# A gated recurrent layer with attention and channel-mixing products: key and gate weights as scaled fp16 pairs on chip

### Which function is being tuned?

```python
def step(h, xs):                                  # 128 steps in sequence
    xzt, xrt, xht = xs
    z = sigmoid(xzt + h @ U_z + vz)
    r = sigmoid(xrt + h @ U_r + vr)
    hh = tanh(xht + r * h @ U + vh)
    h_new = (1.0 - z) * h + z * hh

x = x + block_cumsum(gru(cond, x) @ W.T + bias)   # attention product, blocks of 512
y = ((x * ys) @ weight) * d                       # the "cond" product
y_prev = y one time step earlier, zeros first
xr = mu_r * y + (1.0 - mu_r) * y_prev
xk = mu_k * y + (1.0 - mu_k) * y_prev
r = sigmoid(xr @ W_r)                             # "gate"
k_act = square(relu(xk @ W_k))                    # "key"
x = x + r * (k_act @ W_v)                         # "value"
```

### What does the change do?

`key` and `gate` leave the streamed weights: they are split once into scaled fp16 pairs and stay on chip. The four weights still streamed (`w_r`, `w_z`, `cond`, `value`) take turns in one place, `stream`. The activations xk and xr become fp16 pairs; their scale, a power of two, comes from the largest magnitude of the residual so far, found in each window by VectorE, sent to DRAM and read back to all partitions, and from the largest mixing weight. The scale is undone in the activation that reads the product. In the last window the attention bias is added by ScalarE ahead of the steps.

```diff
-W16 = ["u_r", "u_z", "u_h", "attn"]
-STREAMED = ["w_r", "w_z", "cond", "key", "gate", "value"]
+W16 = ["u_r", "u_z", "u_h", "attn", "key", "gate"]
+STREAMED = ["w_r", "w_z", "cond", "value"]
...
+        stream = sb("stream", [P, KT, 2, D], F32R)
...
+        xr_parts = sb("xr_parts", [P, 2, 2, KT, N], F16)[:, 0]
...
+        xk_parts = sb("xk_parts", [P, 2, 2, KT, N], F16)[:, 0]
...
+            def spread_peak(n):
+                sp.wait_ge(peak_done, n)
+                sp.dma_start(peak_rows, peak[:, :]).then_inc(peak_out, 16)
+                sp.wait_ge(peak_out, 16 * n)
+                sp.dma_start(peaks[:, :], peak_rows.rearrange("p o -> o p").broadcast_to([P, P])).then_inc(peak_in, 16)
...
             def window(g, first=False):
                 q = g - 1
+                spread_peak(peak_count(q))
...
                 for j in range(KT):
                     sp.wait_ge(acc["value"], tiles(q, j))
-                    load_split("w_z", HOME["w_z"], j)
+                    load_split("w_r", j)
                 for m in range(KT):
                     store_out(q, m)
                 for j in range(KT):
                     sp.wait_ge(acc["rproj"], tiles(g + 1, j))
-                    load_split("cond", HOME["cond"], j)
+                    load_split("w_z", j)
                 for m in range(KT):
                     load_res(g, m)
                 for j in range(KT):
                     sp.wait_ge(acc["zproj"], tiles(g + 1, j))
-                    load_split("key", HOME["key"], j)
+                    load_split("cond", j)
...
-                    mm = passes(ps[m][:, :], cols_of(homes[HOME["key"]]), b_parts, k, m, k == 0, k == KT - 1)
+                    mm = passes(ps[m][:, :], half_columns("key"), xk_parts, k, m, k == 0, k == KT - 1)
...
-                by_rows("gate", rows_of(homes[HOME["gate"]]), x_parts, m, ks)
+                by_rows("gate", half_columns("gate"), xr_parts, m, ks)
...
+            def scaled_hi(dst, ready, done, q, m):
+                act.wait_ge(mix_ready, q + 1)
+                act.wait_ge(ready, tiles(q, m))
+                act.mul(dst[:, 0, m], raw[:, m], mix_scale[:, 0:1]).then_inc(done, 1)
...
+            def scaled_lo(dst, hi, done, q, m):
+                dve.wait_ge(hi, tiles(q, m))
+                dve.scalar_tensor_tensor(dst[:, 1, m], raw[:, m], mix_scale[:, 0:1], dst[:, 0, m], ALU.mult, ALU.subtract)\
+                    .then_inc(done, 1)
...
+            def style_peak(q):
+
+                dve.wait_ge(x2_done, tiles(q, KT - 1))
+                dve.tensor_reduce(peak[:, :], x2.rearrange("p k n -> p (k n)"), AX_X, ALU.max,
+                                  apply_absolute_value=True).then_inc(peak_done, 1)
...
+            def mix_bound(n, count, i):
+
+                dve.wait_ge(peak_in, 16 * count)
+                dve.tensor_reduce(peak_now[:, :], peaks[:, :], AX_X, ALU.max).then_inc(run_step, 1)
+                dve.wait_ge(run_step, 4 * n + 2)
+                dve.tensor_tensor(peak_run[:, :], peak_run[:, :], peak_now[:, :], ALU.max).then_inc(run_step, 1)
+                dve.wait_ge(run_step, 4 * n + 3)
+                dve.tensor_scalar(peak_pow[:, :].bitcast(U32), peak_run[:, :].bitcast(U32), EXPONENT, None,
+                                  ALU.bitwise_and).then_inc(run_step, 1)
+                dve.wait_ge(run_step, 4 * n + 4)
+                dve.reciprocal(peak_rec[:, :], peak_pow[:, :]).then_inc(run_step, 1)
+                dve.tensor_scalar(mix_unscale[:, i], mix_back[:, :], peak_pow[:, 0:1], None, ALU.mult)
+                dve.wait_ge(run_step, 4 * n + 5)
+                dve.tensor_scalar(mix_scale[:, i:i + 1], peak_rec[:, :], mix_top[:, 0:1], None, ALU.mult)\
+                    .then_inc(mix_ready, 1)
+                dve.wait_ge(mix_ready, n + 1)
...
                 update(g, 0)
+                if first:
+                    largest("key")
+                    largest("gate")
                 style(q, 0)
...
                 lo_xs(q, 3)
+                style_peak(q)
                 if first:
-                    lo_weight("key")
+                    scale("key")
                 for m in range(KT):
                     take_hproj(g, m)
                 dve.wait_ge(taken["hproj"], tiles(g, KT - 1))
                 new_state(g, 0)
+                if first:
+                    scale("gate")
+                    lo_scaled("key")
+                    mix_weights()
+                mix_bound(q, peak_count(q), 0)
                 take_cond(q, 0)
...
                 last_lo_xs_step()
+                last_peak_of(1)
                 for m in range(KT):
                     last_mix_gate(0, m)
                     if m > 0:
                         last_lo_xr(0, m - 1)
                 last_lo_xr(0, KT - 1)
+                mix_bound(WINDOWS, last_peak(1), 2)
```

More of the change, by code:

```diff
@@ L35 @@
            "attn": 2, "gate": 4, "key": 3, "cond": 1, "value": 4}
-HOME = {"w_h": 2, "w_r": 0, "w_z": 1, "cond": 0, "key": 1, "gate": 0, "value": 1}
+HOME = {"w_h": 2, "w_r": 0, "w_z": 1, "cond": 0, "value": 0}
+KEY, GATE = W16.index("key"), W16.index("gate")
+ROOT_D = 32.0
+MIX_TOP = 2.0 ** 15 / (4.0 * ROOT_D)
 SPLIT_ORDER = ["w_z", "w_h", "w_r", "u_r", "u_z", "u_h", "attn", "cond", "key", "gate", "value"]
@@ L57, in psum @@
             return ctx.enter_context(nc.psum_tensor(name, shape, F32))
+        peak_rows = nc.dram_tensor("peak_rows", (P, 1), F32, kind="Internal").ap()
         kept_split = {n: nc.dram_tensor("kept_" + n, (P, KT, 2 * D), F32, kind="Internal").ap() for n in STREAMED}
-        homes = [sb(f"home{i}", [P, KT, 2, D], F32R) for i in range(3)]
-        wt = {n: sb("w_" + n, [P, 2, KT, D], F16) for n in W16}
-        x_parts = sb("x_parts", [P, 2, KT, N], F32R)
+        stream = sb("stream", [P, KT, 2, D], F32R)
+        with nc.sbuf_tensor("home_z", [P, KT, 2, D], F32R) as home_z:
+            pass
+        wt = {n: sb("w_" + n, [P, 2, KT, D], F16) for n in ("key", "gate")}
+        homes = [stream, home_z, sb("home_h", [P, KT, 2, D], F32R)]
+        wt.update({n: sb("w_" + n, [P, 2, KT, D], F16) for n in W16 if n not in wt})
+        with nc.sbuf_tensor("x_parts", [P, 2, KT, N], F32R) as x_parts:
+            pass
+        xr_parts = sb("xr_parts", [P, 2, 2, KT, N], F16)[:, 0]
         with nc.sbuf_tensor("stage_ab", [P, 4, KT, D], F32) as stage_ab:
             pass
-        a_parts = sb("a_parts", [P, 2, KT, N], F32R)
-        b_parts = sb("b_parts", [P, 2, KT, N], F32R)
+        with nc.sbuf_tensor("a_parts", [P, 2, KT, N], F32R) as a_parts:
+            pass
+        last_xk_parts = sb("last_xk_parts", [P, 2, 2, KT, N], F16)[:, 0]
+        with nc.sbuf_tensor("b_parts", [P, 2, KT, N], F32R) as b_parts:
+            pass
+        xk_parts = sb("xk_parts", [P, 2, 2, KT, N], F16)[:, 0]
         stage_c = sb("stage_c", [P, KT, D])
@@ L103, in gru_ffn_kernel @@
         share = sb("share", [P, P])
+        peak = sb("peak", [P, 1])
+        half_peak = sb("half_peak", [P, KT])
+        peaks = sb("peaks", [P, P])
+        peak_now = sb("peak_now", [P, 1])
+        peak_run = sb("peak_run", [P, 1])
+        peak_pow = sb("peak_pow", [P, 1])
+        peak_rec = sb("peak_rec", [P, 1])
+        mu_pow = sb("mu_pow", [P, 1])
+        mix_top = sb("mix_top", [P, 1])
+        mix_back = sb("mix_back", [P, 2])
+        mix_scale = sb("mix_scale", [P, 3])
+        mix_unscale = sb("mix_unscale", [P, 3, 2])
         zero = sb("zero", [P, 1])
@@ L124, in gru_ffn_kernel @@
         split_stored = {n: sem("stored_" + n) for n in STREAMED}
-        home_in = [[sem(f"home_in{i}_{j}") for j in range(KT)] for i in range(3)]
-        key_used = sem("key_used")
+        stream_in = [sem(f"stream_in{j}") for j in range(KT)]
+        peak_done, peak_out, peak_in = sem("peak_done"), sem("peak_out"), sem("peak_in")
+        half_done, mu_step, run_step, mix_ready = sem("half_done"), sem("mu_step"), sem("run_step"), sem("mix_ready")
+        att_biased = sem("att_biased")
         cleared = sem("cleared")
@@ L249, in piece_of, with half_columns, peak_count, last_peak @@
         def piece_of(name, wp, k):
[L251 to L254, removed]
+            return homes[HOME[name]][:, :, wp].rearrange("p m (k n) -> p k m n", k=KT)[:, k]
         def as_piece(name, a, k):
-            return a[:, k] if name in BY_COLS else a[:, k].rearrange("p (m n) -> p m n", m=KT)
+            return a[:, k].rearrange("p (m n) -> p m n", m=KT)
+        def half_columns(name):
+            return lambda wp, k, m: wt[name][:, wp, k, m * P:(m + 1) * P]
         def loads(name, q):
-            return 3 * q + {"cond": -1, "key": -1, "gate": 0, "value": 0, "rproj": 1, "zproj": 1}[name]
+            return 4 * q + {"cond": -1, "value": 0, "rproj": 1, "zproj": 2}[name]
+        MU_PEAK = 1
+        def peak_count(q):
+            return MU_PEAK + 1 + q
+        def last_peak(h):
+            return peak_count(WINDOWS - 1) + h
         block = ctx.enter_context(nc.Block())
```

(141 more changed lines are left out.)

77 lines of the change are left out of this document (44 added, 33 removed).

### What does the profiler show before the change?

The page is one execution under the profiler, slowest core; times in us unless marked ns, Lnnn a source line. Parts: engine busy times, 40 slices in busy tenths (PEclk is TensorE's granted clock), DMA queues, the critical chain, the costliest instruction groups (busy, mean ns, idle before and its releaser), DMA issues.

```text
span 1999.3 us, 57745 instructions
## 1 busy us (share of the span) xinstructions
PE 1983.0 (99%) x25248; PEld 1646.1 (82%) x25248; DVE 1255.6 (63%) x2230; ACT 570.1 (29%) x1122; POOL 454.6 (23%) x454
## 2 busy tenths in 40 slices
PE   8999999999999999999999999999999999999999
PEld 8878878787887878878788787887878888787898
DVE  6867566475665656656565664756647576575665
ACT  4334132141322323223131231413314132131324
POOL 0213204032140311304122040320403204031142
PEclk9999999999999999999999999999999999999999
DMA  7222724345252442524436244351434525345332
GB/s 298 107 107 84 256 65 159 106 138 169 75 169 96 143 154 91 179 87 134 146 103 194 67 140 133 123 193 62 153 113 129 182 68 166 100 141 183 107 112 80
DMA packets 82726, 265.69 MB, mean 133 GB/s; under 512 B 9297, under 2 KB 10449, under 8 KB 80082
## 3 DMA queue, kind: packets, MB, share of 16 engines
q1 hardware_dynamic: 82514, 262.32, 40.1%
HBM read 232.93 MB, written 29.36 MB: 131 GB/s over the span
## 4 chain that ended last, share of the span: by engine, by line
PE 92%; DVE 5%; ACT 1%; issue 1%; DMA 0%; SPq 0%; DVEq 0%; ACTq 0%
PE ps L398 23%; PE ps L400 22%; PE ps L399 21%; PE ps_r L405 9%; PE ps_c L405 9%; PE ps_z L405 8%; DVE hist L1334 1%; PE ps_last L405 0%; DVE work L1331 0%; DVE yy L1418 0%; DVE work L1303 0%; PE ps_z L724 0%; DVE home L1481 0%; DVE raw L1406 0%; DMA stage_ab<-raw_c_z 0%
## 5 line engine op out<-in xcount | busy, mean ns | idle before, releaser
L398 PE MATMUL ps<-x_parts,home 128*128 128x512 f32 (+1 forms) x1088 | 421.8, 388 | 1.3 <-DVE home L1481 1.2
L400 PE MATMUL ps<-x_parts,home 128*128 128x512 f32 (+1 forms) x1088 | 412.5, 379 | 0.0
L399 PE MATMUL ps<-x_parts,home 128*128 128x512 f32 (+1 forms) x1088 | 411.1, 378 | 0.0
L1223 POOL TENSOR_TENSOR work<-work 128x256 f32<-128x256 f32 x127 | 103.4, 814 | 1273.2 <-ACT work L817 1273.2
L817 ACT ACTIVATE work<-work 128x256 f32<-128x256 f32 x254 | 106.0, 417 | 728.7 <-DVE work L1303 728.7
L400 PEld LDWEIGHTS ps<-x_parts,home 128*128 128x128 f32 x1088 | 205.9, 189 | 39.1
L398 PEld LDWEIGHTS ps<-x_parts,home 128*128 128x128 f32 x1088 | 206.3, 190 | 35.7 <-DVE home L1481 1.7
L399 PEld LDWEIGHTS ps<-x_parts,home 128*128 128x128 f32 x1088 | 206.5, 190 | 35.0
L405 PEld LDWEIGHTS ps_r<-hist,w_u_r 128*128 128x128 f16 x6096 | 184.9, 98 | 38.1 <-issue 27.7
L405 PEld LDWEIGHTS ps_c<-rh_parts,w_u_h 128*128 128x128 f16 x6096 | 186.3, 98 | 32.5 <-issue 26.9
L398 PE MATMUL ps<-a_parts,home 128*128 128x512 f32 (+1 forms) x512 | 204.1, 399 | 0.4 <-DVE yy L1688 0.3
(11 more groups left out here) (143 smaller groups left out, 3018.5 us busy)
## 6 DMA issues: line engine op xcount, KB each, us to landing
home<-kept_cond SPq DMA_DIRECT2D x60, 512.0 KB, 4.6
home<-kept_key SPq DMA_DIRECT2D x60, 512.0 KB, 4.7
home<-kept_gate SPq DMA_DIRECT2D x60, 512.0 KB, 3.9
home<-kept_value SPq DMA_DIRECT2D x60, 512.0 KB, 3.9
home<-kept_w_r SPq DMA_DIRECT2D x56, 512.0 KB, 4.2
home<-kept_w_z SPq DMA_DIRECT2D x56, 512.0 KB, 4.0
raw<-x SPq DMA_DIRECT2D x64, 256.0 KB, 4.3
x<-x SPq DMA_DIRECT2D x60, 256.0 KB, 5.5
```

The source lines that it names most:

```text
L398: pe.matmul(ps_tile, w(0, k, m), data[:, 0, k], start=first, stop=False, **group)
L399: pe.matmul(ps_tile, w(0, k, m), data[:, 1, k], start=False, stop=False, **group)
L400: return pe.matmul(ps_tile, w(1, k, m), data[:, 0, k], start=False, stop=last, **group)
L1223: pool.tensor_tensor(kept, zg, state, ALU.mult).then_inc(zh_done, 1)
```

### What were the times without the change?

| what | before |
|---|---|
| median of 3 runs | 2002.51 us (2001.4 to 2003.78) |
| the profiled execution: time, span | 2001.15 us, 1999.3 us |
| VectorE busy | 1255.6 us, 63% |
| ScalarE busy | 570.1 us, 29% |
| DMA | 265.69 MB, 133 GB/s on the mean |
| granted TensorE clock | 1.0 |

### What happened to the run time?

New time over old: 1.0175, so slower.

The change made the kernel slower: 2037.41 us (2035.63 to 2041.7, 4 runs) against 2003.14 us for the kernel before, run beside it; ratio 1.0175, 95% interval 1.0162 to 1.0187. I had forecast 1977 us.

A forecast was written before the change was run, and what follows sets the result against it. TensorE, busy 1983.0 us (99% of the span), was taken as the bound. Pace 15.6, crossings about 12.5 and the end 2 us made about 30 us; less 5 us of stalls, 25 us: 1977 us, range 1967 to 1989 us.

The forecast's parts named there:

- the round trip through DRAM: In each window, the largest magnitude's trip to DRAM and back would hide under the hidden projection; no duration given.
- The case that I had named for the other side: Round trip ends 4 to 5 us late, candidate product stalls over 2 us in 15 windows: about 2012 us; slower, chance 0.06.
- the slack: At the first `rh_parts`, written 1011.6 and read 1014.07: 2.5 us of slack before the reset gate's delay would matter.
- The chain of six small operations: Extra VectorE work for the scale ahead of `take_cond`, about 1 us, expected to fit in 2.5 us of slack.
- all of TensorE's quicker pace would be seen: In key and gate over 15 windows, fp16 pace gives 15.6 us and fewer crossings about 12.5 us.
- the 30 us: Gain before stalls: 15.6 us of pace, about 12.5 us of crossings, perhaps 2 us from half-width matmuls at the end.
- my 1.85: Gain in each window: 1.0 us from 96 quicker key and gate matmuls, 0.85 us from six fewer float32r crossings.
- I had allowed 3: In the first window, splitting two weights stands in VectorE's way: perhaps 3 us of stall.
- a gain of 2 us and a cost of 2 us: At the end, 192 half-width matmuls may give 2 us; the chain through VectorE costs another 2 us.
- the dropped DMA traffic: Weight loads no longer made would pay nothing, since TensorE doesn't wait for a weight.
- the single streaming place: Leaves each next streamed weight the length of three tiles of a product to arrive, expected to be enough.

### Why was the prediction wrong?

The direction was wrong. The step that failed first is the one on the new dependency, that the round trip through DRAM has the hidden projection (the `hproj` product) to hide under. I had no duration for it and took none. Measured, in the window around 1013 us, it is 7.5 us from the issue of the 512-byte store to the issue of the load, and 4.1 us for the load: 11.5 us, where VectorE reached the wait 10.0 us after the store's issue. The main cause of the slowdown is that VectorE, which works in order, stands still for this round trip: 35.4 us in all, 7.1 of them in the last stage. With only that wait taken away, and all other work kept, the kernel took 2001.1 us instead of 2037.4: 36 us, more than the whole loss of 34 us. The Trainium skill ("DMA: Bandwidth & Descriptors", section "Anatomy of one DMA — SWDGE (gpsimd) path") puts the fixed cost of a DMA issued from GpSimd at about 2 us and warns that completion can be surprisingly late when the write goes to HBM, the chip's DRAM. This store is issued from SyncE; the trace agrees with the warning, and 7.5 us for 128 rows of 4 bytes is far above that figure.

The wait is 36 of the 60 us between the forecast of 1977 us and the measured 2037.4. Another 12 us are the rest of the scale's work (2001.1 us against 1989.3 with none of it in the windows), and 12 us are missing even then (1989.3 against 1977).

The case that I had named for the other side was this very wait, with a chance of 0.06 for slower, and with 35 us as its price. That the price came so close to the measured 36 us was luck: I had put VectorE's wait at 4 to 5 us, where it was 1.5 in the window around 1013 us, and TensorE's stall at over 2 us at the first candidate product of a window, where it was 0.17 us there, and had taken the 35 us from a kernel 25 us faster than before, where without the wait it was 2 us faster.

The second failed step is the slack. I read it at one place, the first candidate product (2.5 us), and set a delay of about 1 us against it. At that place the reading held: in the changed kernel the delay was 2.7 us and TensorE waited 0.17 us. But a delay of VectorE lives on through the steps behind it, and some later products have less slack. TensorE's waits in that window of the changed kernel, at the candidate product of step 1 and the reset products of steps 2, 3 and 4 (the eight steps of a window are numbered from 0):

```profile
1029.41 1.57 PE L434 MATMUL ps_c<-rh_parts,w_u_h 128*128 128x64 f16 x48 [0.17 <-DVE rh_parts L1347]
1035.37 1.57 PE L434 MATMUL ps_r<-hist,w_u_r 128*128 128x64 f16 x48 [0.18 <-DVE hist L1369]
1047.22 1.57 PE L434 MATMUL ps_r<-hist,w_u_r 128*128 128x64 f16 x48 [0.94 <-DVE hist L1369]
1059.97 0.64 PE L434 MATMUL ps_r<-hist,w_u_r 128*128 128x64 f16 x16 [0.98 <-DVE hist L1376]
```

In the kernel before, such a narrow place is the reset product of step 4. The timelines of VectorE and of TensorE there:

```profile
1041.75 1.08 DVE L1341 TENSOR_TENSOR hist<-work,hist 128x256 f16<-128x256 f32 x1
```

```profile
1036.63 1.57 PE L405 MATMUL ps_c<-rh_parts,w_u_h 128*128 128x64 f16 x48
1042.25 1.57 PE L405 MATMUL ps_r<-hist,w_u_r 128*128 128x64 f16 x48
```

The low half of the state is ready at 1042.83; the product's 32 matmuls of the high half take 0.94 us, so it is read at 1043.19: 0.4 us of slack. The chain of six small operations (1.1 us) was sized rightly as a duration and wrongly as free: it costs 0.7 us in each window, 9 us in 13 windows (121.91 us with it and without the wait, 121.19 with neither). Of the 0.7 us, 0.5 come at the reset product of step 4 and 0.2 just ahead of that of step 3. The scale's work put on the kernel before, with float32r products as they were, cost 2.6 us in a window and 62 us in all. There the delay was 3.9 us (a wait of 2.8 and the chain), more than the 2.5 us of slack, and the first candidate product did wait, 1.4 us.

The third failed step is that all of TensorE's quicker pace would be seen. The pace itself was right. (15 windows at 1.0 us are 15.1 us and not 15.6; that is within the rounding of the 30 us.) Key and gate matmuls start 0.216 us apart as forecast. By the Trainium skill ("TensorE: Matmul & The Clock Gate", section "Wait — 56ns, not 53.3ns?") it is 215.7 ns for 512 columns at 2.4 GHz, and the trace agrees. Without the scale's work a window took 1.26 us less than before; with its 0.61 us of wait and drain at the reset product of step 4 added back, that is 1.87 us, against my 1.85. That wait is the part of the expected gain that I had not seen, 8.5 us over 14 windows. Two things use up the 0.4 us of slack. From the start of step 3's candidate product to the reset product of step 4 TensorE took 5.28 us instead of 5.62. And from the same start until the low half of the state was ready it took 6.77 us instead of 6.20: VectorE's four operations on the state took 4.15 us together instead of 3.56, beside GpSimd's squares of the key product. With the squares held back until that state was written, the wait went from step 4 and came up at step 5, and the kernel took 1991.7 us, no less than the 1989.3 with the squares where they were.

In the window before the steady ones VectorE has the two new weights' largest magnitudes to find (2.28 us each) and the weights to split. Without the scale's work TensorE waited 7.1 us in it, where it waited 1.2 in the kernel before; I had allowed 3. Net of the quicker blocks that window was 5.2 us longer. So even without any of the scale's work the kernel took 1989.3 us, 14 us faster than before, and not the 27 us that pace less that allowance gave.

For the last stage I had put a gain of 2 us and a cost of 2 us. The gain came: without the scale's work the stage took 158.5 us instead of 160.6. The cost was 12.4 us (170.9 against 158.5), of which the one wait on the round trip is 7.1. With the reduction of the residual and both DMAs kept, but neither the wait nor the chain, the stage took 164.8 us and the kernel 1996.7; 3.6 us of that stage are a wait of TensorE whose cause stays open.

Two points held. Nothing shows that the dropped DMA traffic (265.69 to 199.75 MB) paid by itself: TensorE didn't wait for weights before. And the single streaming place was enough: in the windows no wait of TensorE is put down to a weight's arrival.

### What carries over to other kernels?

Where one engine is busy for 99% of the span, a new dependency can matter more than the work saved: look for the slack of the in-order engine that it delays at every reader over the whole loop body, not only at the first. A value needed by all partitions in every iteration is dear through DRAM (11.5 us in the window shown); price such a trip by its own, smallest DMA. To put more work between issue and use, or to take the value one iteration late, would be the way out; neither was tried here. When a saving brings a bounding engine closer to its feeders, part of it can end in waits that were not there before: 0.6 of 1.9 us in a window here.

### What was unexpected of the hardware?

A store of 128 rows of 4 bytes to DRAM took 6.7 to 7.9 us from its issue to the next dependent issue, in each of its 17 uses from the first window on. The longest was the last, with no other transfer under way (1984.29 to 1992.15). Output stores of 256 KB landed in 4.8 us (the median). In the view of the DMA engines from 1012 to 1022 us, cut into slices of 0.25 us, all 144 packets of the store issued at 1012.97 fall into the slice that ends at 1014; the load was issued at 1020.45. So over 6 us pass with no packet moving, until the store counts as done. Whether the short rows or the direction make it so was not tried.

VectorE operations with two inputs in SBUF, the on-chip memory, took 1.0 to 1.5 us instead of 0.42 while GpSimd worked. The Trainium skill ("SBUF — State Buffer", section "Who interferes with whom") says that such an operation contends with a GpSimd instruction that reads SBUF; with GpSimd's squares held back the same operations took 0.42 us and those of the next state 1.0 to 1.5 us, so the runs agree.

After TensorE's wait of 7.1 us in the last stage the granted clock was down: 0.75 and 0.58 on the mean of the two stretches below (us, busy us and count of TensorE, its weight loads, VectorE, ScalarE and GpSimd, granted clock, DMA share, GB/s). In the timeline of TensorE under them the fp16 matmuls of 256 columns started 0.21 us apart until 2002.1 and 0.11 us apart from 2002.5 on. That is the 1.2 GHz level and then the 2.4 GHz level; it cost about 1.4 us (14 matmuls at 0.1 us more).

```profile
1992.00:1999.00 7.00, 0.10 (x1) 0.00 (x0) 1.32 (x7) 0.00 (x0) 0.00 (x0) 0.75 0.42 150
1999.00:2003.00 4.00, 3.83 (x21) 2.84 (x22) 2.15 (x6) 2.18 (x5) 0.00 (x0) 0.58 0.70 285
```

```profile
1999.17 0.39 PE L427 MATMUL ps<-xr_parts,w_gate 128*128 128x256 f16 x1 [7.07 <-DVE yy L1800]
1999.36 0.42 PE L428 MATMUL ps<-xr_parts,w_gate 128*128 128x256 f16 x1
1999.57 0.42 PE L429 MATMUL ps<-xr_parts,w_gate 128*128 128x256 f16 x1
...
2002.58 0.27 PE L429 MATMUL ps<-xr_parts,w_gate 128*128 128x256 f16 x1
2002.69 0.27 PE L427 MATMUL ps<-xr_parts,w_gate 128*128 128x256 f16 x1
```
